# Two power steps two and three slots later on GpSimd, one reader two slots later on ACT

## The diff under test

Three entries of the table `AT` change. POOL's power and shift of the first norm (`norm1`) go from slot 5 to slot 8, those of the second norm (`norm2`) from slot 9 to slot 11, and ACT's use of the second (`x_norm`) from slot 12 to slot 14. Iterations, leads and every other step stay. On POOL, `norm1` now stands behind the scatters of slots 5 to 7 and ahead of that of slot 8; `norm2` stands behind that of slot 10 and ahead of that of slot 11, and behind the gathers of slots 9 and 10. On ACT, `x_norm` stands behind the units of slots 13 and 14 and right ahead of `z_norm`.

```diff
-AT = dict(text_load=(5, 8), text_stats=(4, 3), text_var=(4, 4), norm1=(4, 5), z_norm=(4, 14),
+AT = dict(text_load=(5, 8), text_stats=(4, 3), text_var=(4, 4), norm1=(4, 8), z_norm=(4, 14),
           z_T=(3, 11), text_decay=(3, 12), text_sums=(3, 13), text_y=(3, 14),
-          mix=(2, 5), mixed=(2, 6), mixed_stats=(2, 7), mixed_var=(2, 8), norm2=(2, 9), x_norm=(2, 12),
+          mix=(2, 5), mixed=(2, 6), mixed_stats=(2, 7), mixed_var=(2, 8), norm2=(2, 11), x_norm=(2, 14),
```

## The program it belongs to

```python
def _layernorm(x, axis=-1, eps=1e-05):
    m = jnp.mean(x, axis=axis, keepdims=True)
    v = jnp.var(x, axis=axis, keepdims=True)
    return (x - m) / jnp.sqrt(v + eps)
...
h = _L0_tok_ref(x, L0_tok_gamma, L0_tok_beta, L0_tok_W, L0_tok_b)
h = jnp.concatenate([h, txt], axis=1)
h = h + _L0_attn_ref(_layernorm(h, axis=-1), L0_attn_log_decay, L0_attn_mix_w, L0_attn_mix_b)
h = h + _L0_ffn_ref(_layernorm(h, axis=-1), L0_ffn_Wg, L0_ffn_Wgu, L0_ffn_bgu, L0_ffn_Wd, L0_ffn_bd)
```

## The kernel as it stood

| | |
|---|---|
| median of 3 runs (lowest to highest) | 777.89 us (777.68 to 777.95) |
| the profiled execution: time, span | 779.29 us, 777.5 us |
| mean granted clock of TensorE | 0.815 of full |
| PE, DVE, ACT, POOL busy | 579.0, 463.0, 235.7, 474.0 us |
| indirect DMAs that POOL issues: scatters, gathers | 180, 180 |

### Its profile

One profiled execution on the slowest core, in us unless ns is written; L12 is line 12 of the kernel. 1 busy time (PEld: TensorE's weight loads), 2 busy tenths in 40 slices (PEclk: granted clock), 3 DMA queues, 4 the chain that ended last, 5 costly groups with the idle time before them and its releaser, 6 DMA issues. The chain is left out here.

```text
span 777.5 us, 12251 instructions
## 1 busy us (share of the span) xinstructions
PE 579.0 (74%) x3221; PEld 510.3 (66%) x3221; DVE 463.0 (60%) x1838; ACT 235.7 (30%) x576; POOL 474.0 (61%) x504
## 2 busy tenths in 40 slices
PE   3793558666896986799998988889798788988200
PEld 2692447654775775688787877779687676887100
DVE  4667787765546567747767666736565553565322
ACT  3511412210423233234344441434433232433000
POOL 5513377734757564547776775637777772777674
PEclk9997556765968688769989896979999989999755
DMA  7298000204446353367776665569878787999322
GB/s 151 58 319 204 14 24 26 84 15 165 124 144 169 114 174 107 109 204 225 209 220 200 181 211 179 154 215 274 248 214 248 253 239 222 292 315 296 100 81 61
DMA packets 85130, 132.93 MB, mean 171 GB/s; under 512 B 14818, under 2 KB 58330, under 8 KB 85062
## 3 DMA queue, kind: packets, MB, share of 16 engines
q1 hardware_dynamic: 73062, 109.39, 46.9%
q0 software_dynamic: 11520, 22.35, 9.4%
q10 hardware_dynamic: 480, 0.41, 0.4%
HBM read 92.01 MB, written 43.75 MB: 175 GB/s over the span
## 5 line engine op out<-in xcount | busy, mean ns | idle before, releaser
L619 PE MATMUL gu<-space,wts 128*128 128x256 f32 x912 | 252.8, 419 | 1.8 <-DVE space L1491 1.8
L1051 POOL DMA_INDIRECT xbuf<-x,pos x180 | 185.0, 1028 | 68.5 <-issue 59.2
L1065 POOL DMA_INDIRECT gat<-ybuf,ypos x180 | 176.7, 982 | 72.3 <-issue 56.9
L1491 DVE SCALAR_TENSOR_TENSOR space<-gu,wts,space 128x256 f32<-128x256 f32 x228 | 108.4, 481 | 186.3 <-ACT space L947 113.5
L947 ACT ACTIVATE space<-gu,wts 128x256 f32<-128x256 f32 x228 | 107.2, 472 | 318.3 <-PE gu L619 311.5
L619 PEld LDWEIGHTS gu<-space,wts 128*128 128x128 f32 x912 | 181.2, 213 | 24.5 <-DVE space L1491 2.6
L619 PEld LDWEIGHTS dn<-wts,space 128*128 128x128 f32 x912 | 128.4, 206 | 34.5 <-DVE space L1491 28.2
L619 PE MATMUL dn<-wts,space 128*128 128x128 f32 x912 | 132.4, 292 | 20.8 <-DVE space L1491 20.0
L993 POOL TENSOR_TENSOR rs<-ve,nhalf 128x4 f32<-128x4 f32 (+2 forms) x39 | 41.3, 1058 | 74.0 <-DVE ve L1288 43.3
L791 PE MATMUL xTp<-cst,space 128*128 128x128 f32 x228 | 51.1, 310 | 20.3 <-DMA space<-xbuf 20.2
L1500 DVE TENSOR_TENSOR space<-dn,wts 128x256 f32<-128x256 f32 x114 | 47.3, 415 | 3.8 <-PE dn L619 3.7
(11 more groups left out here) (190 smaller groups left out, 690.2 us busy)
## 6 DMA issues: line engine op xcount, KB each, us to landing
wts<-wall SPq DMA_DIRECT2D x114, 450.0 KB, 4.5
space<-xbuf SPq DMA_DIRECT2D x114, 128.0 KB
ybuf<-space SPq DMA_DIRECT2D x114, 128.0 KB
xt<-in_txt_dram SPq DMA_DIRECT2D x16, 256.0 KB, 4.1
xbuf<-zero_rows SPq DMA_DIRECT2D x4, 1024.0 KB, 11.2
xbuf<-zero_rows SPq DMA_DIRECT2D x32, 128.0 KB
out_dram<-gat SPq DMA_DIRECT2D x16, 256.0 KB
xbuf<-x,pos POOLq DMA_INDIRECT x180
```

The costliest lines, as they stand in the source:

```text
L619: return nc.tensor.matmul(o, l, r, start=a, stop=z_)
L1051: nc.gpsimd.indirect_dma_start(out=xbuf, out_offset=bass.IndirectOffsetOnAxis(pos[0:p, c:c + 1], 0), in_=x2[n % NX2][0:p, m // 2 * D:(m // ...
L1065: nc.gpsimd.indirect_dma_start(out=gat[b][0:p, (k * W4 + j) * D:(k * W4 + j + 1) * D], out_offset=None, in_=ybuf[g], in_offset=bass.Indire ...
L1491: V.scalar_tensor_tensor(hid[q % 4], gu_ps[q % 3][:, SLOT:2 * SLOT], wts[k % NW][:, W_B + HT + t:W_B + HT + t + 1], sil[q % 3], ALU.add, A ...
```

## Measured

Faster: a run takes 0.58% less time than it did.

The changed kernel is faster: the ratio to the kernel before is 0.9942, with a 95% interval of 0.9917 to 0.9967, from 17 runs of each (medians of all of them 773.28 and 777.68 us). That is 4.5 us less (2.6 to 6.5), where 3.9 were forecast; 773.28 lies inside the range of 769.0 to 780.6. Single runs lie between 767.18 and 780.34 us for the changed kernel and, but for one of 1777.81, between 771.41 and 789.48 for the one before. That is some 2%, more than the three runs shown before let one expect, so terms of 1 or 2 us have to be read from the traces and not from the times.

A forecast was written before the change was run, and what follows sets the result against it. No engine was full; waits between engines were priced stage by stage. On the 777.5 us span, +3.7 - 4.4 + 0.2 - 1.1 - 2.3 gave 773.6; against the 777.89 median, 774.0 us, range 769.0 to 780.6.

The forecast's parts named there:

- Part 1: Iteration -2: norm2 of chunk 0 queues behind the moments' power, x_T(0) later; cost 3.7 us, carried to the end.
- the start is swallowed: Rival: DVE's gaps up to 131.5 us take half of the 3.7 us start cost; total 769.9 us, chance 0.17.
- Part 2: ACT, iterations 5, 6, 9, 10: silu no longer waits behind x_norm; gain 4.4 us, bounds 0 and 6.5.
- a gain of 1.5: Iteration 5: with the silu first, PE's ranks start near 211.95 instead of 213.47 us, gaining 1.5 us.
- one sign of being wrong: PE ahead of the ranks: the forecast counts as wrong if the mask still comes last there.
- Part 3: POOL: norm2 behind the fifth scatter and gathers delays the shift, mattering only in iterations 7 and 9; +0.2 and 0.55 us.
- Part 4: POOL: norm1 later frees about 0.5 us per text iteration, used at sums of chunks 1 and 2; gain 1.1 us.
- Part 5: POOL, iterations 19 and 20: a scatter fills the long idle, chunk 5's last gather goes sooner; gain 2.3 us, bounds 1.3 and 4.5.
- from there POOL hardly stops: POOL from iteration 19's long idle on: one 1.3 us scatter goes into it, then next to no waiting.
- (a): Rival: the start cost stays, gains vanish into neighbouring waits except POOL's 1.3 us scatter; 780.3 us, slower, chance 0.20.
- (b): Rival: cost and gains cancel, with half the silu and norm1 gains and the scatter alone; 777.6 us, chance 0.18.
- (c): Rival: half the start cost is swallowed and chunk 5's sum comes 4.5 us sooner; 769.9 us, chance 0.17.

The follow-up runs named there:

- e_early: Kernel before with all three steps in their new slots only up to iteration 3; ratio 1.0046 to the kernel before, 3.6 us slower.
- e_no0: Kernel before with the whole change except in iteration -2 (chunk 0), which keeps the old slots; ratio 0.9894 to the kernel before.
- e_norm1: Kernel before with norm1 alone moved to slot 8, in all iterations; ratio 0.9954 to the kernel before, 3.6 us faster.
- e_xnorm: Kernel before with x_norm alone moved to slot 14, in all iterations; ratio 0.9892 to the kernel before, 8.4 us faster.
- e_x_n1: Kernel before with norm1 in slot 8 and x_norm in slot 14, norm2 left in slot 9; ratio 0.9885 to the kernel before.
- e_mid: Kernel before with the new slots only in iterations 4 to 11 (group 0's tiles); ratio 0.9888 to the kernel before, 8.7 us faster.
- e_late: Kernel before with the new slots only from iteration 12 on; ratio 0.9979 to the kernel before (0.9942 to 1.0015).
- e_norm2: Kernel before with norm2 alone moved to slot 11, in all iterations; ratio 1.0109 to the kernel before, 8.5 us slower.
- e_fill6: Kernel before, slots unchanged, with ten unused matmuls on PE in its wait for the mask ahead of chunk 6's ranks; ratio 0.9947.
- e_it5_pause: Kernel before with x_norm in slot 14 in iteration 5 alone, plus 16 unused DVE searches that restore PE's pause; ratio 1.0003.

## Looking back

### Why the prediction was right, point by point

The forecast of -3.9 us stands beside a measured -4.5 (-6.5 to -2.6). The sign, the place of the cost and the place of the largest gain were right. The terms were not all of the right size, and one of the errors hid another.

**Part 1, the queue behind the moments: right.** Predicted +3.7, measured +3.5. The timeline of the changed kernel, to be laid beside the earlier trace rows:

```profile
81.36 0.56 POOL L993 TENSOR_TENSOR ims<-ims,nhalf 104x1 f32<-104x1 f32 x1 [8.20 <-DVE ims L1165]
81.89 1.01 POOL L993 TENSOR_TENSOR rs<-ve,nhalf 104x4 f32<-104x4 f32 x1
...
83.28 1.65 ACT L929 ACTIVATE x<-h_img,sh,rs 104x128 f32<-104x128 f32 x4 [18.53 <-POOL sh L1035]
...
84.98 0.96 PE L744 MATMUL tr<-cst,x 104*128 104x104 f32 x4 [3.90 <-ACT x L929]
...
88.36 0.69 DVE L1268 TENSOR_TENSOR h_img<-mx,h_img 104x512 f32<-104x512 f32 x1 [5.61 <-PE mx L619]
```

POOL stood 8.20 us ahead of the power of the moments and the second power began right behind it. The wait of x_T(0) is now for x_norm. DVE's idle ahead of the sum of chunk 1 grew from 2.03 to 5.61, by 3.6: that is the cost, in the engine that this stage runs on. It was carried to pos 4 (108.8 us from the first sum after 105.0) and, by the times of e_early and e_no0, to the end. The rival that the start is swallowed is refuted.

**Part 2, x_norm behind the silu: right in its mechanism, too small.** The timeline of the changed kernel in iteration 5, beside the earlier trace rows:

```profile
210.89 1.89 PE L619 MATMUL gu<-space,wts 128*128 128x256 f32 x8
...
214.47 0.58 PE L744 MATMUL tr<-cst,x 104*128 104x104 f32 x4 [0.80 <-ACT x L929]
214.83 0.26 PE L619 MATMUL mx<-mask,tri_r 128*128 128x32 f32 x1
...
215.66 1.03 PE L619 MATMUL gu<-space,wts 128*128 128x256 f32 x4
```

```profile
211.96 0.47 ACT L947 ACTIVATE space<-gu,wts 128x256 f32<-128x256 f32 x1 [1.50 <-PE gu L619]
...
212.77 1.65 ACT L929 ACTIVATE x<-h_img,sh,rs 104x128 f32<-104x128 f32 x4
```

The silu stands ahead of x_norm, the mask is there when x_T is done, and the ranks start with no idle time. From the first matmul of the pair of units to the ranks it was 5.67 us (207.80 to 213.47) and is 3.94: 1.7 us gained, 1.5 predicted. But pos 5 to pos 6 shrank by 3.4 us, in all six kernels alike (13.6 to 13.8 after 17.2). The other 1.7 is the clock: behind the pause the ranks, the tile and the sums ran at 0.50, without it at 1.00. The step that failed is "a gain of 1.5", which priced the idle time of PE and not the matmuls behind it; e_norm1, with the pause but with the clock still up, shows them apart, as far as one trace can (15.6: about 1.6 for the clock, 1.9 for the waits).

The ranks after iterations 9 and 10 in the changed kernel, beside the earlier trace rows:

```profile
283.87 0.26 PE L619 MATMUL mx<-mask,tri_r 104*104 104x16 f32 x1 [1.08 <-DVE mask L1328]
...
300.46 0.28 PE L619 MATMUL mx<-mask,tri_r 128*128 128x32 f32 x1 [0.33 <-DVE mask L1328]
```

Idle fell from 1.59 to 1.08 and from 2.25 to 0.33; "gone after iteration 9" was wrong, "smaller after 10" right, and one sign of being wrong came up: in both places the mask still came last. In e_xnorm and e_x_n1, where norm2 stands in its old slot, the idle time after iteration 9 is gone, but PE idles 1.94 us ahead of the x_T just before, where it idles 0.26 in the changed kernel. Over the stage (pos 4 to 12), where 4.2 was predicted, the changed kernel, e_mid and e_no0 gained 6.3, 6.4 and 6.7, e_xnorm 10.0. The clock is a part of that which I can only bound, because it also falls and rises elsewhere in the stage: kernels with the old x_norm took from 144.4 to 154.4 us there. The 0 at which I costed the two norms back to back in iterations 12 to 18 holds: pos 12 to 18 is 142.0 on average with them (after, e_late, e_no0, e_xnorm, e_x_n1; 138.6 to 144.1 in single traces) and 141.7 without (before, e_early, e_mid, e_norm2, e_norm1, e_fill6, e_it5_pause).

**Part 3, norm2 later on POOL: priced in the wrong iterations.** "That matters only in iterations 7 and 9" failed. The wait came in iteration 6, where the prediction had only a gain of 0.6. ACT's x_norm of chunk 8 and the x_T behind it in the changed kernel, then ACT's row in the kernel before:

```profile
226.59 1.65 ACT L929 ACTIVATE x<-h_img,sh,rs 104x128 f32<-104x128 f32 x4 [1.60 <-POOL sh L1035]
...
228.28 0.58 PE L744 MATMUL tr<-cst,x 104*128 104x104 f32 x4 [1.84 <-ACT x L929]
```

```profile
228.74 1.65 ACT L929 ACTIVATE x<-h_img,sh,rs 104x128 f32<-104x128 f32 x4 [0.19 <-POOL sh L1035]
```

In the three kernels with both norm2 and x_norm moved in this iteration (after, e_mid, e_no0) POOL began this power 1.0 us behind its variance, because a scatter stood ahead of it, and PE idled 1.84 us ahead of x_T(8). With x_norm moved and norm2 in its old slot (e_xnorm, e_x_n1) the power began 0.15 us behind the variance and PE idled 0.1. In two of the three the clock was mostly at its lower level behind that pause: pos 7 to 8 took 18.6 us at a mean clock of 0.68 in the changed kernel and 18.9 at 0.68 in e_mid, but 16.8 at 0.89 in e_no0, after 16.4 at 0.87 before. The 0.2 predicted for iteration 7 can't be told from the clock.

**Part 4, the sums of chunks 1 and 2: wrong.** In the changed kernel the first had no idle time and the second 1.49 us:

```profile
455.13 1.14 DVE L1511 SCALAR_TENSOR_TENSOR gat<-gat,w,h_img 104x128 f32<-104x128 f32 x4 [1.49 <-DMA gat<-ybuf,ypos]
```

That looks like the gain of 1.1 forecast, but the same wait was 2.51 us at the first sum in e_late and 4.16 in e_norm1, both with norm1 in its new slot. pos 12 to 18 took 141.9 us on average with norm1 moved there (after, e_late, e_no0, e_norm1, e_x_n1) and 141.7 without. The step "norm1 later gives 0.5 us an iteration, used where a gather is late" read two waits of one execution as fixed; they move by some 4 us from one kernel to the next. What e_norm1's 3.6 us are made of stays open.

**Part 5, POOL's stretch: the steps came, the carrying did not.** In the changed kernel POOL, iterations 19 and 20, then PE, beside the earlier trace rows:

```profile
511.49 1.03 POOL L993 TENSOR_TENSOR rs<-ve,nhalf 128x4 f32<-128x4 f32 x1 [10.32 <-DVE ve L1288]
...
532.48 1.01 POOL L1051 DMA_INDIRECT xbuf<-x,pos  x1 [1.38 <-DVE pos L1377]
```

```profile
553.03 1.16 PE L619 MATMUL dn<-wts,space 128*128 128x128 f32 x8 [0.76 <-DVE space L1491]
...
568.82 1.16 PE L619 MATMUL dn<-wts,space 128*128 128x128 f32 x8 [1.70 <-DVE space L1491]
...
585.60 2.08 PE L619 MATMUL dn<-wts,space 128*128 128x128 f32 x8 [5.16 <-DVE space L1491]
```

One scatter went into the long idle (11.94 to 10.32 us), PE's stall on chunk 5 fell from 4.95 to 0.76, and POOL no longer waited for the positions of chunk 21 (1.29 us before), as forecast. But "from there POOL hardly stops" failed: POOL was done early and waited 1.38 us for the positions of chunk 20, which in the trace before took the usual 0.30 between two issues. A stall of 1.70 us on chunk 6 is new, and that on chunk 7 grew from 3.04 to 5.16, so that PE's stalls of over 0.5 us in the 75 us behind the positions of chunk 20 add up to 10.8 us after 9.0. The other traces say the same with smaller numbers. The stall on chunk 5 is 1.4 us on average in the four with norm2 moved there (after, e_late, e_no0, e_norm2; 0.76 to 2.44) and 3.3 in the eight without (2.66 to 4.95, of which the 4.95 that the prediction read is the longest); those on chunks 6 and 7 together are 5.2 after 3.8. Of the 1.9 us won at chunk 5 1.3 are lost at the next two. pos 18 to the end is 300.4 us on average with norm2 moved there (after, e_late, e_no0, e_norm2) and 302.0 without (before, e_early, e_mid, e_xnorm, e_norm1, e_fill6, e_x_n1, e_it5_pause): 1.6 us less, between 297.8 and 303.9 in single traces. e_late's time agrees with 1.6 and with nothing. Of the 2.3 predicted, some 1.6 may be there; it isn't shown. The sum of chunk 5 still waited 0.99 us for its last gather (4.47 before). By the estimate from the Trainium skill that the prediction weighed (DMA: Bandwidth & Descriptors, Anatomy of one DMA — SWDGE (gpsimd) path) it would not have waited in either kernel; the traces don't agree with it in this busy stretch.

**Sum.** +3.5, -6.5 (parts 2 and 3), 0 and -1.6 make -4.6, beside -4.5 by the times. That the forecast of -3.9 came out so near was in part luck, because a gain that was too small by 2.3 stood beside two that were too large by 1.8. Of the rivals, (a) had the cost right and took the gains as swallowed, which e_mid refutes; (b) falls by the measured interval, which leaves no change out; (c) falls with e_early, and its 8 us lie outside the measured interval. One reading of the prediction was wrong without weight in the sum: behind 631 us stand 96 gathers, and the 32 it names are those behind 728.

### What to carry to other kernels

When a step moves by slots, first look at what its new slot already holds: one entry of the table put a power behind another that waits for a different engine, and that cost 3.5 of the 8 us that the rest gave. Of the three moved steps the reader on ACT that let a ready silu pass carried most of the gain. Leaving the second power where it was came out better than moving it along everywhere (0.9885 and 0.9892 after 0.9942), but no better than moving it everywhere except in chunk 0 (0.9894). And a pause of PE in a stretch that runs at full clock can cost more than its length: price the matmuls behind it at both clock levels.

### What the runs showed of the hardware

A pause of 1.73 us ahead of the ranks, with 0.6 to 0.8 us of idle shortly before it, was followed by 10 us and more at the 1.2 GHz level in six of the seven traces that had it; in the seventh (e_norm1) the clock fell some 3 us later, in a pause of 1.66. In none of the six kernels without that pause did it fall before pos 6. So in those six the pause cost its own length and about as much again in the 10 us behind it, and ten matmuls without use made the kernel faster (0.9947).

The same instructions in the same order took between 151.2 and 154.4 us from pos 4 to 12 in three traces (before, e_early, e_late). A difference of a few us between two traces of this kernel can be the clock's alone, and should be seen in a third trace before it is put down to a change.
